# Decoder layer on one core: the linear attention of batch 0 placed ahead of the branch on the mask, row maxima and turns placed elsewhere in the steps of the passes

### What does this kernel compute?

```python
# linear attention
xn = layer_norm(x, gamma, beta)
q, k, v = heads(xn @ Wqkv)            # 16 heads of 16
q, k = elu(q) + 1, elu(k) + 1
kv = einsum('bhld,bhle->bhde', k, v)
den = einsum('bhld,bhd->bhl', q, k.sum(axis=2)) + 1e-6
a = x + (einsum('bhld,bhde->bhle', q, kv) / den) @ Wout
x1 = layernorm(x + a)
# cross attention: masked keys get -inf
s = einsum('bhqd,bhkd->bhqk', x1 @ Wq + bq, ctx @ Wk + bk) * 0.25
p = softmax(where(mask, -inf, s))
x2 = layernorm(x1 + (p @ (ctx @ Wv + bv)) @ Wp + bp)
# experts: two of eight by sigmoid(x2 @ router_w.T), weights normalised
y = sum(combine[e] * (relu(x2 @ W1[e]) ** 2 @ W2[e]) for e in experts)
out = layernorm(x2 + y)
```

### What does the change do?

The list is cut in two. `FIRST_ORDER` holds stages that every engine runs ahead of the branch: the linear attention of batch 0 with its layer norm, half of the key and value products of batch 1, and the turn of the context of batch 0. The mask's check and the flag become stages of that list. The mask is loaded behind the first three weight pieces and the rows of batch 1, into another buffer, and the last keys' context is loaded without the flag. The low parts of the first three pieces go from GpSimd to VectorE; for batch 0 VectorE also makes the high part of the normalised rows, as a copy, in place of a second ScalarE pass. The linear attention's division takes one tile of denominators and two of numerators in place of four tiles of both. Behind the branch, the rest of batch 1's linear attention stands between the row maxima of pass 0; in the passes `maxima` stands ahead of a step's `values`, and some `norm`, `qturn` and `qturn2` stages move. The experts keep their order.

```diff
-WARM_UP = (42, 20, 30)
+WARM_UP = (42, 36)
...
+FIRST_ORDER = """
+enter 1, q 0, kv 0 0, kv 0 1, round 3, kv 0 2, kv 0 3, turn xnT 1, count, least, sum 0, context early, split xnT 1,
+linear 0, round 4, round 5, round 6, csplit early, flag, kv 1 0, turn aoT 0, kv 1 1, round 7, attended 0"""
 FEW_KEYS_ORDER = """
-enter 1, kv 0, round 3, q 0, turn xnT 1, round 4, sum 0, context 0 0, linear 0, round 5, kv 1,
-turn aoT 0, round 6, q 1, round 7, keys 0 0, sum 1, attended 0, linear 1, kturn 0 0, turn x1T 0, keys 0 1, query 0, qstack 0, turn aoT 1, kturn 0 1, context 1 0, qturn 0 0, qturn 0 1, qturn 0 2,
-qturn 0 3, maxima 0 0, maxima 0 1, maxima 0 2, maxima 0 3, attended 1, qturn2 0 0, qturn2 0 1,
-qturn2 0 2, qturn2 0 3,
+keys 0 0, turn x1T 0, keys 0 1, query 0, kturn 0 0, qstack 0, kv 1 2, kv 1 3, kturn 0 1,
+qturn 0 0, qturn 0 1, qturn 0 2, qturn 0 3, maxima 0 0, maxima 0 1, q 1, maxima 0 2, sum 1, maxima 0 3, linear 1,
+context 1 0, csplit 1 0, qturn2 0 0, qturn2 0 1, turn aoT 1, qturn2 0 2, qturn2 0 3, attended 1,
 probs 0 0 0, qstack 1, keys 1 0, qturn 1 0, qturn 1 1, qturn 1 2, qturn 1 3, maxima 1 0,
-probs 0 0 1, values 0 0 0, maxima 1 1, kturn 1 0, qturn2 1 0,
-probs 0 1 0, turn x1T 1, values 0 0 1, maxima 1 2, keys 1 1, qturn2 1 1,
-probs 0 1 1, values 0 1 0, maxima 1 3, qturn2 1 2, kturn 1 1, query 1, qstack 2, norm 0 0, values 0 1 1,
-qturn2 1 3, qturn 2 0, qturn 2 1, qturn 2 2, qturn 2 3,
-probs 1 0 0, maxima 2 0, norm 0 1,
-probs 1 0 1, values 1 0 0, maxima 2 1, qturn2 2 0,
-probs 1 1 0, values 1 0 1, maxima 2 2, qturn2 2 1,
-probs 1 1 1, values 1 1 0, maxima 2 3, qturn2 2 2, qstack 3, norm 1 0, values 1 1 1, qturn2 2 3,
-qturn 3 0, qturn 3 1, qturn 3 2, qturn 3 3,
-probs 2 0 0, maxima 3 0, norm 1 1,
-probs 2 0 1, maxima 3 1, values 2 0 0, qturn2 3 0, turn oxT 0,
+probs 0 0 1, maxima 1 1, values 0 0 0, kturn 1 0, qturn2 1 0,
+probs 0 1 0, turn x1T 1, maxima 1 2, keys 1 1, values 0 0 1, qturn2 1 1, query 1, qstack 2,
+probs 0 1 1, maxima 1 3, values 0 1 0, qturn2 1 2, kturn 1 1, norm 0 0, qturn 2 0, qturn 2 1, values 0 1 1,
+qturn 2 2, qturn 2 3, qturn2 1 3, qstack 3,
+probs 1 0 0, maxima 2 0,
+probs 1 0 1, maxima 2 1, norm 0 1, values 1 0 0, qturn2 2 0,
+probs 1 1 0, maxima 2 2, values 1 0 1, qturn2 2 1,
+probs 1 1 1, maxima 2 3, values 1 1 0, qturn2 2 2, qturn 3 0, qturn 3 1, norm 1 0, values 1 1 1,
+qturn 3 2, qturn 3 3, qturn2 2 3,
+probs 2 0 0, maxima 3 0,
+probs 2 0 1, maxima 3 1, norm 1 1, values 2 0 0, qturn2 3 0, turn oxT 0,
 probs 2 1 0, maxima 3 2, values 2 0 1, qturn2 3 1,
-probs 2 1 1, maxima 3 3, values 2 1 0, project 0, qturn2 3 2, settle 0, norm 2 0, values 2 1 1,
-qturn2 3 3,
-probs 3 0 0, norm 2 1,
-probs 3 0 1, values 3 0 0, turn x2T 0,
+probs 2 1 1, maxima 3 3, values 2 1 0, qturn2 3 2, project 0, qturn2 3 3,
+probs 3 0 0, settle 0, norm 2 0, values 2 1 1,
+probs 3 0 1, norm 2 1, values 3 0 0, turn x2T 0,
 probs 3 1 0, values 3 0 1, route 0, shares 0, experts 1,
...
-    pieces = ["wqkv1", "wqkv2", "wqkv0", "wkv0", "wkv1", "wout", "wq", "wp"]
+    pieces = ["wqkv0", "wqkv1", "wqkv2", "wout", "wkv0", "wkv1", "wq", "wp"]
+    EARLY_PIECES = 3
...
-    MALL = share[:, 0:S2 * MROWS // 4].bitcast(U8).rearrange("p (r k) -> p r k", k=S2)
-    MLAST = m["mterm"][:, 0:1024].bitcast(BF16).rearrange("p (r k) -> p r k", r=MROWS)
+    MALL = m["mterm"][:, 0:S2 * MROWS // 4].bitcast(U8).rearrange("p (r k) -> p r k", k=S2)
+    MLAST = m["tmp"][:, 0:2, :].rearrange("p a b -> p (a b)").bitcast(BF16).rearrange("p (r k) -> p r k", r=MROWS)
...
-            sp.dma_start(MALL, io["mask"].rearrange("b o (p r) k -> (b o p) r k", r=MROWS)
-                         ).then_inc(s["mask_loaded"], 16)
+            for n in range(2):
+                load_raw(n)
             with nc.allow_non_contiguous_dma("256 elements each, once"):
                 for name in ("gamma", "beta"):
                     sp.dma_start(m[name[:3]][:, :], io[name].rearrange("(c p) -> p c", p=P)).then_inc(s["small"], 16)
-            for n in range(2):
-                load_raw(n)
+            load_raw(2)
             for t in range(NT, B * NT):
                 sp.dma_start(m["xr"][:, t, :],
                              io["x"][1, (t - NT) * P:(t - NT + 1) * P, :]).then_inc(s["x_loaded"][t], 16)
-            for n in range(2, NRAW):
+            sp.dma_start(MALL, io["mask"].rearrange("b o (p r) k -> (b o p) r k", r=MROWS)
+                         ).then_inc(s["mask_loaded"], 16)
+            for n in range(3, NRAW):
                 load_raw(n)
+            for b in range(B):
+
+                sp.dma_start(m["cx"][:, b, :, :], io["ctx"][b, SKIPPED:S2, :].rearrange("(k p) d -> p k d", p=P)
+                             ).then_inc(s["cx_loaded"][b], 16)
...
+            pool.wait_ge(s["xn_ready"], B * NT)
             pool.wait_ge(s["mask_loaded"], 16)
             pool.tensor_copy(MLAST, MALL[:, :, SKIPPED:S2]).then_inc(s["mask_cast"], 1)
 
             for n, name in enumerate(pieces):
+                if n < EARLY_PIECES:
+                    continue
+                if n == EARLY_PIECES + 1:
+
+                    pool.wait_ge(s["xt_split"], B * NC)
 
                 pool.wait_ge(s["w_high"], n + 1)
...
-                        for part in "Hf":
+                        for part in "Hf"[1 - b:]:
...
             round_piece(2)
+            for stage, *at in FIRST:
+                if stage == "kv":
+                    linear_kv(*at)
+                elif stage == "q":
+                    linear_q(*at)
+                elif stage == "turn":
+                    evacuate(*at)
+                elif stage == "round":
+                    round_piece(*at)
+                elif stage == "context":
+                    context(0, ("cT", "early"), None)
...
+                        if b == 0:
+                            chain(dve.tensor_copy(xt("H", b, c), xt("f", b, c)))
                         dve.tensor_tensor(xt("L", b, c), xt("f", b, c), xt("H", b, c).bitcast(F32),
                                           ALU.subtract).then_inc(s["xt_split"], 1)
...
+                rl = m["rl"][:, :, :]
+                filled(dve, "den", b)
+                chain(dve.tensor_scalar(rl, bank("den", b)[:, 0:NT * H].rearrange("p (i h) -> p i h", i=NT),
+                                        DEN_EPS, None, ALU.add))
+                dve.reciprocal(rl, rl).then_inc(s["dve_emptied"], 1)
+                emptied(dve, "den", b)
                 if b:
 
                     filled(dve, "aoT", 0, NC - 1)
-                for i in range(NT):
-                    filled(dve, "nd", b, i)
-                    pt = bank("nd", b, i)[:, 0:NC * 136].rearrange("p (c v) -> p c v", c=NC)
-                    rd = m["rd"][:, i % 2, :].rearrange("p (c h) -> p c h", c=NC)
-                    chain(dve.tensor_scalar(rd, pt[:, :, P:P + HH], DEN_EPS, None, ALU.add))
-                    chain(dve.reciprocal(rd, rd))
-                    dve.tensor_tensor(ON[:, i, :].rearrange("p (c h e) -> p c h e", c=NC, e=HD),
-                                      pt[:, :, 0:P].rearrange("p c (h e) -> p c h e", e=HD),
-                                      rd.unsqueeze(3).broadcast_to([P, NC, HH, HD]),
-                                      ALU.mult).then_inc(s["dve_emptied"], 1)
+                for g in range(2):
+                    filled(dve, "num", b, g)
+                    dve.tensor_tensor(ON[:, 2 * g:2 * g + 2, :].rearrange("p i (h e) -> p (i h) e", e=HD),
+                                      bank("num", b, g)[:, :].rearrange("p (a e) -> p a e", e=HD),
+                                      rl[:, 2 * g:2 * g + 2, :].rearrange("p i h -> p (i h)").unsqueeze(2).broadcast_to(
+                                          [P, 2 * H, HD]), ALU.mult).then_inc(s["dve_emptied"], 1)
...
-            dve.wait_ge(s["mask_loaded"], 16)
-            dve.tensor_reduce(m["least"][:, 0:1], MALL[:, :, 0:SKIPPED].bitcast(U16), AX.XY, ALU.min)
+            def low_piece(n):
+
+                dve.wait_ge(s["w_high"], n + 1)
+                src = m["raw"][:, raw_slot(n)[0], :].rearrange("p (c n) -> p c n", c=2)
+                dve.tensor_tensor(piece("L", pieces[n]), src, piece("H", pieces[n]).bitcast(F32),
+                                  ALU.subtract).then_inc(s["w_split"], 1)
+
+            for n in range(2):
+                low_piece(n)
+            dve.memset(V1[:, :, :, P:P + 1], 1.0).then_inc(s["ks_ready"], 1)
             split_rows("xnT", 0)
-
-
-            dve.wait_ge(s["mask_counted"], 1)
-            counts = banks[7][:, 0:2 * B]
-            chain(dve.tensor_scalar(m["odd"][:, :], counts, -float(S), None, ALU.add))
-            chain(dve.tensor_tensor(m["odd"][:, :], m["odd"][:, :], counts, ALU.mult))
-            chain(dve.tensor_reduce(m["least"][:, 1:2], m["odd"][:, :], AX.X, ALU.min))
-            dve.tensor_tensor(m["least"][:, 0:1], m["least"][:, 0:1], m["least"][:, 1:2],
-                              ALU.add).then_inc(s["mask_least"], 1)
```

(225 more changed lines are left out.)

44 lines of the change are left out of this document (16 added, 28 removed).

### Where does the old version spend its time?

The page is one execution under the profiler, slowest core; times in us unless marked ns, Lnnn a source line. Parts: engine busy times, 40 slices in busy tenths (PEclk is TensorE's granted clock), DMA queues, the critical chain, the costliest instruction groups (busy, mean ns, idle before and its releaser), DMA issues.

```text
span 343.1 us, 5468 instructions
## 1 busy us (share of the span) xinstructions
PE 295.6 (86%) x1909; PEld 240.0 (70%) x1909; DVE 241.1 (70%) x606; ACT 152.1 (44%) x281; POOL 85.9 (25%) x114
## 2 busy tenths in 40 slices
PE   5496996989799888898698979979999999999790
PEld 5385896868556544555357959868889899999680
DVE  6775569689958467668265994977766766567946
ACT  1538461230865564762674324324444444444320
POOL 3602140591505760300000000135434343000000
PEclk9989898765989989879899989999999999999996
DMA  7724210032000040200000000021111100000101
GB/s 228 222 73 93 63 41 21 3 92 62 2 0 2 0 124 0 61 3 1 2 0 0 2 0 3 0 61 58 37 50 46 32 0 1 3 0 2 61 5 65
DMA packets 18867, 13.02 MB, mean 38 GB/s; under 512 B 3856, under 2 KB 18704, under 8 KB 18704
## 3 DMA queue, kind: packets, MB, share of 16 engines
q1 hardware_dynamic: 18832, 12.60, 12.5%
HBM read 11.54 MB, written 1.05 MB: 37 GB/s over the span
## 4 chain that ended last, share of the span: by engine, by line
PE 64%; DVE 19%; ACT 7%; issue 3%; DMA 3%; SPq 2%; POOL 1%; ACTq 0%; DVEq 0%
PE bank L1313 26%; PE bank L1580 19%; DVE mx L1137 5%; PE bank L1520 4%; ACT pr L853 3%; PE bank L1421 3%; PE bank L1477 3%; PE bank L1495 2%; PE bank L1330 2%; DMA raw<-in_L_attn_Wqkv 2%; PE bank L1530 1%; DVE xr L967 1%; DVE st L939 1%; DVE qt L1217 1%; DVE xr L1229 1%
## 5 line engine op out<-in xcount | busy, mean ns | idle before, releaser
L873 ACT ACTIVATE xtf<-bank 128x512 f32<-128x512 f32 x48 | 28.7, 598 | 81.4 <-PE bank L1313 81.4
L1212 DVE TENSOR_TENSOR mterm<-xtf 128x512 f32<-128x512 f32 x48 | 35.4, 738 | 35.8 <-ACT xtf L873 35.6
L1137 DVE TENSOR_REDUCE mx<-bank 128x2 f32<-128x512 f32 x64 | 39.9, 685 | 16.4 <-PE bank L1477 16.4
L1580 PE MATMUL bank<-weH,qt 128*128 128x256 f32 x192 | 38.8, 285 | 3.9 <-DVE qt L1217 3.6
L1580 PEld LDWEIGHTS bank<-weH,qt 128*128 128x128 f32 x192 | 31.4, 190 | 6.8 <-DVE qt L1217 5.3
L1217 DVE TENSOR_TENSOR qt<-mterm,qt 128x512 fp32r<-128x512 f32 x48 | 34.2, 712 | 1.6
L649 POOL CAST weH<-raw 128x512 fp32r<-128x512 f32 x12 | 9.3, 772 | 99.0 <-PE bank L1580 99.0
L881 ACT ACTIVATE qt<-xtf 128x512 fp32r<-128x512 f32 x48 | 30.4, 633 | 1.5
L1229 DVE SCALAR_TENSOR_TENSOR xr<-bank,comb,xr 128x256 f32<-128x256 f32 x64 | 26.7, 476 | 1.9 <-PE bank L1580 1.9
L1580 PE MATMUL bank<-weL,qt 128*128 128x256 f32 x96 | 27.1, 282 | 0.0
L1313 PE MATMUL bank<-xtH,weH 128*128 128x512 f32 x48 | 19.3, 403 | 0.0
(11 more groups left out here) (229 smaller groups left out, 733.4 us busy)
## 6 DMA issues: line engine op xcount, KB each, us to landing
raw<-in_L_ffn_w SPq DMA_DIRECT2D x48, 128.0 KB, 2.2
xr<-in_x SPq DMA_DIRECT2D x8, 128.0 KB, 3.8
share<-in_mask_Bx1xSxS_bk SPq DMA_DIRECT2D x1, 1024.0 KB, 7.3
out<-xr SPq DMA_DIRECT2D x4, 256.0 KB, 2.5
raw<-in_L_attn_Wqkv SPq DMA_DIRECT2D x3, 256.0 KB, 6.7
cx<-in_ctx SPq DMA_DIRECT2D x2, 256.0 KB, 2.9
raw<-in_L_xattn_Wk SPq DMA_DIRECT2D x2, 128.0 KB, 3.9
raw<-in_L_xattn_Wv SPq DMA_DIRECT2D x2, 128.0 KB, 4.8
```

What stands on the lines that cost most here:

```text
L873: act.activation(HID[:, n % 2, :], bank("h", n)[:, :], ACT.Relu).then_inc(s["act_emptied"], 1)
L1137: dve.tensor_reduce(m["mx"][:, i, first:first + 3:2, 0], bank("smax", j, i, n)[:, :].rearrange("p (h k) -> p h k", h=2), AX.X, ALU.max).th ...
L1212: chain(dve.tensor_tensor(HLOW[:, n % 2, :], HID[:, n % 2, :], HID[:, n % 2, :], ALU.mult))
L1580: ins = pe.matmul(y, {"H": HHI, "L": HLO}[x_][:, n % 2, i * P:(i + 1) * P], expert_weights(y_, u)[:, D:2 * D], start=(k == 0 and p == 0 an ...
```

### What were the times without the change?

| | before |
|---|---|
| median of 3 executions | 347.43 us (347.34 to 352.95) |
| the profiled execution | 344.84 us, its span 343.1 us |
| PE busy | 295.6 us (86%) |
| DVE busy | 241.1 us (70%) |
| ACT busy | 152.1 us (44%) |
| POOL busy | 85.9 us (25%) |
| DMA, 16 engines | 13.02 MB, 12.9% of the span |
| granted TensorE clock, mean | 0.922 of full speed |
| chain that ended last | PE 64%, DVE 19%, ACT 7%, issue 3%, DMA 3% |

### What was predicted before the run?

It took PE's late start, then a busy PE to about 66 us, DVE from 72 to 94 and PE in the passes as bounds; 7 + 2.8 + 3.2 + 2 less about 4.5 gave 10.5 us, so 337 us (330.5 to 343).

### Did it help?

The kernel now needs 1.9% more time.

The changed kernel takes 353.92 us (median of 4, 351.73 to 356.12) against 347.51 us for the kernel before, a ratio of 1.0186 with a 95% interval of 1.0094 to 1.0279: about 6 us slower. The profiled execution took 351.73 us, its span 350.0 us, at a mean granted clock of 0.904 (before 0.922). PE is busy for 303.0 us in place of 295.6, with 18 more products; DVE, ACT and POOL are busy for 238.3, 151.2 and 82.0 us, each a little less than before.

A forecast was written before the change was run, and what follows sets the result against it.

The forecast's parts named there:

- The order of the passes: In the passes PE waits 6.7 us for copies ahead of `norm`, some for row maxima; new order may return 2 us.
- way to a slower kernel: Up to the first `values`: DVE sets the pace, PE's clock stays low, ending near 351 us; chance of slower 0.06.
- The earlier start: At the start: with the mask behind the weights, PE's first product moves from 20.1 to about 13 us, gaining 7 us.
- the wait for the context: Ahead of the branch: the context is loaded long before it is needed, which removes a wait of 2.8 us.
- The wait of 3.2 us ahead of the turn of x1: Batch 1's division ahead of x1's turn: this wait goes, since batch 0's x1 no longer stands behind it; 3.2 us gained.
- additions: DVE low parts and copies 3.5 us, mask's minimum 2.5, branch 1, batch 1 among maxima perhaps 3; 4.5 on the path.

### Why was the prediction wrong?

The forecast was 337 us, 10.5 us faster, from an earlier start and a slightly better order in the passes. The kernel became 6 us slower. The main cause is the new order of the steps in the passes: put alone into the kernel of before it gave 354.53 us (ratio 1.0193), and with the old order put back the changed kernel took 343.58 us in place of 353.92. The order costs some 10 us on the new front, as all that the change does ahead of the passes is called here, and 7 on the old one. That front brings about 4 us with the old order and less than 1 with the new one. Most of the order's cost shows at TensorE's clock: in the passes PE needed 10.0 us more for the same products, at a granted clock of 0.75 in place of 0.90.

**The order of the passes, taken as a gain of 2 us: the step that failed, and its sign was wrong.** The prediction read 6.7 us of waits ahead of `norm`, whose turn needs copies by ScalarE, and supposed that moving stages would shorten them. They grew to 8.5 us. In the old list the 24 dense products of `query 1` stand right ahead of the first `norm`, and between the last turn of pass 1's queries with their maxima and the first `probs` of pass 1, which needs it, stand sixteen other turns. The new list moved `query 1` a step ahead, so this `norm` waits; and it left no other product of PE between that last turn and `probs`, which now waits for the turn's copy. The changed kernel's timeline of PE at that border:

```profile
110.69 0.66 PE L1636 MATMUL bank<-ident,tmp 128*128 128x128 f32 x4 [1.48 <-ACT tmp L909]
...
115.09 0.74 PE L1601 MATMUL bank<-lin,kt 64*128 64x512 f32 x4 [0.99 <-ACT lin L884]
...
120.46 1.11 PE L1636 MATMUL bank<-ident,tmp 128*128 128x128 f32 x4 [0.68 <-ACT tmp L909]
```

Three waits of 1.48, 0.99 and 0.68 us are small. The four transposes of the first `norm` took 0.66 us and those of the second 1.11: in between, ahead of the third wait, the granted clock fell to a half, and it stayed there from about 119 to 153 us, while PE was busy for 18.37 of the 20 us from 120 to 140. Two windows of the changed kernel at the ends of that stretch:

```profile
118.00:120.00 2.00, 1.74 (x11) 1.13 (x9) 1.93 (x5) 2.00 (x5) 1.95 (x4) 0.76 0.00 0
...
152.00:154.00 2.00, 2.00 (x11) 1.38 (x10) 0.69 (x1) 1.56 (x4) 0.00 (x0) 0.71 0.00 0
```

Which of the waits brought the fall is not shown. With the old order on the same front PE also waits at this border, 1.33 and 0.97 us, and its clock stayed full up to about 136 us:

```profile
112.32 1.56 PE L1539 MATMUL bank<-identr,mq 128*128 128x128 f32 x16 [1.33 <-POOL mq L729]
...
117.45 0.66 PE L1637 MATMUL bank<-ident,tmp 128*128 128x128 f32 x4 [0.97 <-ACT tmp L910]
```
```profile
134.00:136.00 2.00, 1.91 (x10) 1.18 (x8) 1.25 (x3) 2.00 (x6) 1.92 (x3) 1.00 0.30 88
136.00:138.00 2.00, 1.03 (x6) 0.71 (x4) 1.58 (x5) 1.04 (x3) 0.02 (x1) 0.68 0.52 142
```

**The clock was left out of the sum for the passes.** The prediction named the low clock only ahead of them, as its way to a slower kernel. Over the passes the clock fell from 0.90 to 0.75, and PE needed 87.5 us for the products that had taken 77.5. Against the old order on the same front, too, the passes are 10.7 us longer (101.5 against 90.8), of which 8.4 us are PE's busy time for the same 504 products, at 0.75 against 0.87, and 2.3 us are waits. That this is a cause was shown by adding work: sixteen unread products ahead of each `norm` and ten ahead of each pass's first `probs` brought the changed kernel from 353.92 to 345.08 us, with the clock in the passes at 0.91. The clock fell near 121 us with this fill too, but was full again at about 127 us and not at 153:

```profile
120.00:122.00 2.00, 2.00 (x11) 1.65 (x11) 1.93 (x5) 2.00 (x5) 2.00 (x4) 0.59 0.00 0
...
126.00:128.00 2.00, 2.00 (x15) 1.25 (x11) 0.06 (x1) 0.67 (x2) 1.88 (x3) 0.70 0.43 131
```

With the same products in the old order the time went from 343.58 to 340.5. So by the medians 5.8 of the 10.3 us between the orders go with the fill and 4.6 remain; by the ratios to the kernel before, about 3 go and 7 remain. The filled new order still ran at half clock for some of the time (0.83 from 120 to 140 us, against 1.00 in the filled old order), and how what remains divides between that and the order itself was not settled.

The Trainium skill, page "TensorE: Matmul & The Clock Gate", section "Part 1: The HAM clock gate (the "warmup" mystery)", says that "the default state is throttled, and activity releases the throttle". The filled run agrees: more products, 0.91 in place of 0.75.

**Two parts of the order, neither the whole.** With only `norm`, the turns and `query 1` moved the kernel took 349.1 us (ratio to the kernel before 1.0005), with only the row maxima ahead of the values 348.0 (0.9968), with both 353.92 (1.0186), with neither 343.58 (0.9889). Each part seems to cost some 3 to 5 us; the intervals are too wide to say more, or to say whether the two add up to the 10.3. The first part adds 2.2 us of idle time, and the clock in the passes was 0.76 with it, against 0.87 with neither. For the second the traces show no added wait in total; the clock was 0.84, and by which of its steps it costs was not settled.

**The earlier start, right where it was costed.** The first linear product was to move from 20.1 to about 13 us and came at 12.94; the wait for the context (2.8 us) went. The wait of 3.2 us ahead of the turn of x1 did not go, since that turn still follows its own layer norm at once: the turn starts at 42.1 us, after a wait of 3.4. The prediction had put the wait down to batch 1's division; in the kernel before, the layer norm itself ended at 57.54 us, and only about the last 1.0 us can have been the division's:

```profile
56.16 1.38 DVE L967 TENSOR_SCALAR xr<-xr,mv,rv 128x256 f32<-128x256 f32 x4
```
```profile
58.52 1.94 PE L1330 MATMUL bank<-ident,xr 128*128 128x128 f32 x8 [3.23 <-DVE tmp L1022]
```

Batch 0 gained most: the first scores for its row maxima come 17.8 us earlier, at 54.0, in part because stages of batch 1's linear attention that stood ahead of them now stand behind.

**What the front is worth, mis-sized: 8.5 us forecast (13 less 4.5 of additions), about 4 measured.** (The 4 us are 347.51 less 343.58, with the old order put back; the interval of that ratio, 0.9774 to 1.0004, just reaches no change.) The additions had been listed at 3.5, 2.5, 1 and about 3 us, 10 in all, and entered as 4.5 without saying which of them stand on the path. The sum followed batch 0, but by the order of the stages the passes come behind batch 1: its layer norm stands on DVE ahead of the keys of batch 1 and the maxima of pass 1, and PE's `values` of pass 0 stand behind those scores. That norm ended at 86.8 us, in place of 91.95: 5.1 us earlier and not 17.8. Its linear attention now stands between the row maxima. Its division was done with DVE at 69.9 to 74.2 us, waiting on PE, and PE's step had become slower: two groups of 16 products, denominators and numerators apart, took 2.84 and 3.61 us of the chain at a clock of 0.57 (66.9 to 73.5 us), where one group of 16 had done both in 2.01 us at full clock:

```profile
66.99 2.84 PE bank L1453 x16
69.83 3.61 PE bank L1460 x16
```

That the place of batch 1's stages holds the front back is read from the trace; no run moved them.

**The prediction's own way to a slower kernel** gave 351 us for the case that DVE sets the stretch up to the first `values` and the clock stays low there. That the time was near is luck, since the place was another: that stretch became shorter (first values product at 91.3 us in place of 94.5) with a higher clock (0.88 in place of 0.65 from 72 to 90 us), and the loss lies behind it.

### What carries over to other kernels?

A step that moves a dense block of products away from a place where TensorE waits can cost several times the wait, if the clock falls there (here 2.8 us more of waiting in the passes came with 10.0 us more of busy time for the same products): before an order is changed, read the granted clock by stage and look for what covers each wait now. Short waits can so be worth covering, and unread products in a PSUM tile that is already claimed are a cheap test (here 8.8 us back, for 126 products in the passes). When the work of one of two inputs is moved ahead, follow the other one: the stage that joins them ends with the later.

### What did the hardware show?

- At half clock PE can look fully used and stay there: 18.37 of 20 us busy, clock 0.50 throughout, from 120 to 140 us of the changed kernel. Eight values products that took 0.99 us of the chain at full clock took 1.86.
- Executions of one and the same kernel spread with the clock that they were granted: with only `norm`, the turns and `query 1` moved, 344.9 us at a mean of 0.926 and 349.87 at 0.899.
- A narrow product of float32 that loads its own weights was hardly cheaper here than a wide one. Sixteen products with 8 columns took 1.95 us and sixteen with 128 columns 2.03, at full clock, beside 16 weight loads of 1.86 and 1.87 us; before, sixteen with 136 columns had taken 2.01. Splitting denominators from numerators about doubled PE's time for that step:

```profile
26.03 1.95 PE L1453 MATMUL bank<-share 128*128 128x8 f32 x16 [0.33 <-DVE share L1047]
...
27.84 2.03 PE L1460 MATMUL bank<-share 128*128 128x128 f32 x16
```
